# Eight attention tiles normed and the attention weights cast inside the first FFN's last gate and up; a rearranged head; one GpSimd product for four scaled identities

**Profiler page.** One profiled execution on the slowest core, in us unless ns is written; L12 is line 12 of the kernel. 1 busy time (PEld: TensorE's weight loads), 2 busy tenths in 40 slices (PEclk: granted clock), 3 DMA queues, 4 the chain that ended last, 5 costly groups with the idle time before them and its releaser, 6 DMA issues.

```text
span 1816.4 us, 23775 instructions; the slowest of 8 cores (1801.2 to 1816.4 us)
## 1 busy us (share of the span) xinstructions
PE 1709.1 (94%) x8180; PEld 782.0 (43%) x8344; DVE 675.7 (37%) x1081; ACT 514.0 (28%) x754; POOL 348.7 (19%) x567
## 2 busy tenths in 40 slices
PE   4788999999999899999999699989999999999998
PEld 2333344443444344444444344444444444444444
DVE  2247756667642223132132352363342231231111
ACT  3566646556531112022031011222221020120110
POOL 4899958763210000000001000000000000000000
PEclk9999999999999999999999899999999999999999
DMA  7767676754547420110202750243650210201101
GB/s 143 131 93 128 104 144 112 169 128 67 150 133 219 142 74 24 64 53 24 85 32 53 168 162 35 73 155 122 214 182 31 84 47 31 86 25 52 42 1 58
DMA packets 57300, 174.33 MB, mean 96 GB/s; under 512 B 7488, under 2 KB 7616, under 8 KB 56416
## 3 DMA queue, kind: packets, MB, share of 16 engines
q1 hardware_dynamic: 39312, 111.31, 19.3%
q0 software_dynamic: 10960, 36.31, 14.4%
q10 hardware_dynamic: 6912, 25.17, 3.5%
HBM read 175.52 MB, written 52.43 MB: 125 GB/s over the span
## 4 chain that ended last, share of the span: by engine, by line
PE 81%; DMA 8%; DVE 3%; issue 3%; ACT 2%; DVEq 1%; SPq 1%; POOL 1%; ACTq 0%; POOLq 0%
PE ps_s L568 35%; PE ps L655 16%; PE ps_s L461 5%; PE ps L538 4%; PE ps L473 4%; PE ps L767 3%; PE ps_s L724 3%; PE ps_s L503 3%; PE ps L695 2%; DMA xs<-xrm 2%; PE ps L683 2%; DMA ar<-xs 2%; DMA xin<-x 2%; PE ps_s L695 1%; PE ps_s L683 1%
## 5 line engine op out<-in xcount | busy, mean ns | idle before, releaser
L655 PE MATMUL ps<-wd,h 128*128 128x512 bf16 x1506 | 333.9, 381 | 4.9 <-DVE fxnt_b L1098 3.1
L568 PE MATMUL ps_s<-fxnt_b,wgu 128*128 128x512 bf16 x1503 | 331.2, 379 | 1.7
L785 ACT ACTIVATE gs<-ps_s 128x512 f32<-128x512 f32 x180 | 107.5, 597 | 746.9 <-PE ps_s L568 735.2
L1008 DVE TENSOR_TENSOR h<-gs,ps_s 128x512 bf16<-128x512 f32 x180 | 123.7, 687 | 439.0 <-ACT gs L785 438.7
L655 PEld LDWEIGHTS ps<-wd,h 128*128 128x128 bf16 x1536 | 150.7, 98 | 186.5 <-issue 7.5
L568 PEld LDWEIGHTS ps_s<-fxnt_b,wgu 128*128 128x128 bf16 x1536 | 150.1, 98 | 179.8
L1291 POOL TENSOR_SCALAR dg<-ident_s,convw 128x128 bf16<-128x128 bf16 x256 | 181.4, 722 | 15.1 <-DMA mask_s<-mask 15.1
L568 PE MATMUL ps_s<-xnt,wgu 128*128 128x512 bf16 x751 | 171.0, 383 | 4.6 <-DVE h L1008 3.5
L568 PE MATMUL ps_s<-fxnt_a,wgu 128*128 128x512 bf16 x751 | 165.7, 379 | 0.8
L1132 DVE SCALAR_TENSOR_TENSOR xr<-ps,xr 128x512 f32<-128x512 f32 x64 | 41.2, 686 | 255.0 <-PE ps L655 246.1
L461 PE MATMUL ps_s<-xnt,win 128*128 128x512 bf16 x503 | 126.5, 394 | 2.8 <-ACT xnt L799 1.2
(11 more groups left out here) (134 smaller groups left out, 1508.0 us busy)
## 6 DMA issues: line engine op xcount, KB each, us to landing
xr<-xs SPq DMA_DIRECT2D x60, 512.0 KB, 4.1
wgu<-wgu_c SPq DMA_DIRECT2D x48, 512.0 KB, 7.4
wgu_c<-wgu_i POOLq DMA_DIRECT2D x24, 512.0 KB, 7.4
wd<-wd_c SPq DMA_DIRECT2D x48, 256.0 KB, 7.2
win<-w_in POOLq DMA_DIRECT2D x32, 256.0 KB, 6.6
xrm<-x SPq DMA_DIRECT2D x32, 256.0 KB, 4.3
xs<-xrm SPq DMA_DIRECT2D x32, 256.0 KB, 4.1
xs<-xr ACTq DMA_DIRECT2D x16, 512.0 KB, 2.7
```

Of the source, the lines that this page charges most:

```text
L568: i = e.matmul(psb[2 * (hi % 2) + gu], wgu[f][hi][:, col:col + P], fxnt[f][c % 2][:, dj * 512:(dj + 1) * 512], start=(dj == 0), stop=(dj = ...
L655: i = e.matmul(psb[4 + 2 * (tt % 2) + half], hsb[f][hi][:, tt * P:(tt + 1) * P], wd[hi][:, half * 512:(half + 1) * 512], start=(hi == 0), ...
L785: e.activation(gsb(f, c, hi)[:], psb[2 * (hi % 2)], AF.Silu, scale=1.0 / 127.0).then_inc(f_silu, 1)
L1008: e.tensor_mul(hsb[f][hi][:], gsb(f, c, hi)[:], psb[2 * (hi % 2) + 1]).then_inc(f_h, 1)
```

**Timings so far.**

- time, median of 3 runs: 1812.07 us (1810.59 to 1814.63)
- profiled execution, its own time: 1818.38 us
- its span, slowest core (cores: 1801.2 to 1816.4): 1816.4 us
- TensorE busy: 1709.1 us (94%)
- VectorE, ScalarE, GpSimd busy: 675.7, 514.0, 348.7 us
- `dg` on GpSimd, L1291, 128x128 bf16: x256, 722 ns each, 181.4 us
- `y` on GpSimd, L1306, 128x512 bf16: x64, 1159 ns each, 74.2 us
- 90 to 136 us: TensorE, GpSimd busy: 40.00, 42.63 us of 46

**Reference program.**

```python
def hybrid(x):                                   # per core: L = 2048, D = 1024
    x = x + mamba(layernorm(x))
    x = x + ffn(layernorm(x))
    x = x + attn(layernorm(x))
    return x + ffn(layernorm(x))

def mamba(x):                                    # DI = 2048
    xc, z = split(x @ W_in)
    u = silu(causal_conv4(xc, conv_w))           # depthwise, 4 taps
    dt_raw, B_raw = split(u @ W_x)               # 16 + 16
    dt = clip(softplus(dt_raw @ W_dt + b_dt), 1e-4, 1)
    ys = scan(h = h * (1 - dt) + u * (B_raw @ W_Bp))
    return ((ys + D_param * u) * silu(z)) @ W_out

def attn(x):                                     # one head of 1024, Q = x
    K, V = split(x @ W.T)
    return x + softmax(causal(x @ K.T)) @ V

def ffn(x):                                      # hidden 3072, int weights / 127
    return (silu(x @ wg.T) * (x @ wu.T)) @ wd.T
```

**Patch.** Head: the constants go out on ScalarE's queue, the identity first and with a semaphore of its own; GpSimd's first weight loads wait for tile 1. Tiles 4 to 7 are loaded into the four first buffers again, with one inverse root for all four in step 12. GpSimd makes the four scaled identities with one product of broadcast views. `w_x` is padded to 64 columns instead of 128. First FFN, last chunk: tiles 0 to 7 of attention are normed, transposed and evacuated beside gate and up; the casts of `wt` start one by one as gate and up products are done with the space; only statistics and norms of tiles 8 to 11 remain beside the down products, and their transposes move into keys and values.

```diff
+def grid(view, off, outer, inner):
+    return bass.AP(view.tensor, view.offset + off,
+                   [list(view.ap[0]), [outer, 4], [inner, P]])
...
-    ln_at = {16 * k + 5 + 2 * tt: 4 * (k + 1) + tt for k in range(4) for tt in range(4)}
+    ln_at = {16 * k + 5 + 2 * tt: 4 * (k + 1) + tt for k in range(1, 4) for tt in range(4)}
...
 sp_program
-        e.dma_start(ident[:], ident_e[:]).then_inc(d_const, 16)
...
+        def load_hx(t):
+            e.wait_ge(m_xn, t - 3)
+            e.wait_ge(m_xcmm, t)
+            e.dma_start(hx[t % 4][:], x_ext[t * P:(t + 1) * P, :]).then_inc(d_hx[t % 4], 16)
...
-        for tt in range(4):
-            load_x(0, "ln", 4, tt)
+        for t in range(8):
+            load_x(0, "ln", NKF + t // 4, t % 4)
         for tt in range(3):
             load_x(0, "res", 3, tt)
         e.wait_ge(f_h, 4 * NH)
...
-        for t in range(4, 7):
+        for t in range(8, 11):
             load_a(t)
         load_x(0, "res", 3, 3)
-        for t in range(7, 12):
-            load_a(t)
+        load_a(11)
...
 pe_program, mamba steps
+            if n in (13, 14):
+                m_transpose(2 * n - 22)
+                m_transpose(2 * n - 21)
...
 pe_program, ffn
+                    if f == 0 and c == NKF - 1:
+                        if hi in (4, 9, 14, 19):
+                            g = hi // 5
+                            if g == 0:
+                                e.wait_ge(f_res, tile_of(f, c, 0))
+                            f_transpose(0, NKF + g // 2, g % 2)
...
-                    if f == 0 and c == 3 and tt >= 1:
-                        a_transpose(tt + 1)
...
 pe_program, attention
                 keys(c)
                 if c < 2:
+                    a_transpose(2 * c + 4)
+                values(c)
+                if c < 2:
                     a_transpose(2 * c + 5)
-                values(c)
-                if c == 0:
-                    a_transpose(6)
...
 act_program
+        def m_rstd4():
+            e.wait_ge(l_mv, 8)
+            e.wait_ge(m_xn, 4)
+            e.activation(lln[:, 0:4], blocks(lmv[:], 1, 2, 4, 1), AF.Ln, bias=eps[:, 0:1])
+            e.drain()
+            e.activation(lrs[:, 0:4], lln[:, 0:4], AF.Exp, scale=-0.5).then_inc(l_rs, 4)
...
+        e.dma_start(ident[:], ident_e[:]).then_inc(d_id, 16)
+        e.dma_start(convw[:], conv_wt[:]).then_inc(d_const, 16)
...
+            if n == 12:
+                m_rstd4()
...
+                        if hi in (1, 6, 11, 16):
+                            f_rstd(0, NKF + hi // 10, hi // 5 % 2)
...
 dve_program, mamba steps
+            if 8 <= n < 12:
+                m_stats(n - 4)
+            if n in (12, 13):
+                m_norm(2 * n - 20)
+                m_norm(2 * n - 19)
+            if n in (14, 15):
+                m_evac(2 * n - 24)
+                m_evac(2 * n - 23)
...
 dve_program, ffn
                     elif f == 0 and c == 3:
-                        if hi in (2, 10):
-                            h_stats(hi // 8)
-                        if hi in (5, 13):
-                            h_norm(hi // 8)
-                        if hi in (8, 16):
-                            f_evac(0, NKF, hi // 8 - 1)
+                        if hi in (0, 5, 10, 15):
+                            h_stats(hi // 5)
+                        if hi in (2, 7, 12, 17):
+                            h_norm(hi // 5)
+                        if hi in (5, 10, 15, 20):
+                            h_evac(hi // 5 - 1)
...
                 if f == 0 and c == 3:
-                    a_stats(2)
-                    a_norm(2)
                     residual(f, c, 0)
-                    a_stats(3)
-                    a_evac(2)
-                    a_norm(3)
+                    a_stats(4)
                     residual(f, c, 1)
-                    a_stats(4)
-                    a_evac(3)
                     a_norm(4)
+                    a_stats(5)
                     residual(f, c, 2)
-                    a_stats(5)
-                    a_evac(4)
-                    a_norm(5)
                     residual(f, c, 3)
...
 pool_program
-            for s in range(4):
-                i = e.tensor_scalar(dg[n % 2][:, s * P:(s + 1) * P], ident[:],
-                                    convw[:, 4 * ci + s:4 * ci + s + 1], None, op0=ALU.mult)
-            i.then_inc(m_diag, 1)
+            e.tensor_tensor(grid(dg[n % 2][:], 0, P, 1), grid(ident[:], 0, 0, 1),
+                            grid(convw[:], 4 * ci, 1, 0), op=ALU.mult).then_inc(m_diag, 1)
...
+        e.wait_ge(d_hx[1], 16)
         for j in range(3):
             load_win(j)
...
-        e.wait_ge(f_umm, 4 * NH)
         for halfw in range(2):
             for dj in range(ND):
                 if halfw == 1 and dj == 6:
                     e.wait_ge(f_dn, 16)
+                elif dj % 2 == 0:
+                    e.wait_ge(f_umm, 3 * NH + 4 * halfw + dj // 2 + 1)
                 e.dma_start(wt[halfw][:, dj * 1024:(dj + 1) * 1024],
```

More of the change, by code:

```diff
@@ L44, in build_nc @@
     conv_wt = nc.dram_tensor("conv_wt", [P, 64], F32, kind="ExternalInput")
-    w_x = nc.dram_tensor("w_x", [P, NCI * P], F32, kind="ExternalInput")
+    w_x = nc.dram_tensor("w_x", [P, NCI * 64], F32, kind="ExternalInput")
     w_dt = nc.dram_tensor("w_dt", [16, DI], F32, kind="ExternalInput")
@@ L101, in build_nc @@
     ta = sb("ta", F0 + 86016, 4 * 512, F32)
-    wx = sb("wx", F0 + 94208, 2048, BF16)
+    wx = sb("wx", F0 + 94208, NCI * 64, BF16)
     wout = sb("wout", F0 + 98304, 16384, BF16)
@@ L160, in S @@
         return nc.alloc_semaphore(name)
+    d_id = S("d_id")
     d_const, d_wx, d_wdb, d_wo = S("d_const"), S("d_wx"), S("d_wdb"), S("d_wo")
@@ L217, in build_nc @@
         for c in range(NKF):
-            if c + 1 < NKF + (f == 0):
+            if f == 0 and c == NKF - 1:
+                ring += [(0, "ln", NKF + h, tt) for h in range(2) for tt in range(4)]
+            elif c + 1 < NKF:
                 ring += [(f, "ln", c + 1, tt) for tt in range(4)]
@@ L233, in ln_of @@
     def ln_of(f, c, tt):
-        return tile_of(f, c, tt) - 4 + 4 * f
+        return tile_of(f, c, tt) - 4 + 8 * f
     def ln_group(f, c, gi):
-        return (f * NKF + c) * 2 + gi - 1 + 2 * f
+        return (f * NKF + c) * 2 + gi - 1 + 4 * f
     def gsb(f, c, hi):
@@ L312, in load_x @@
             src = xs1 if f == 0 else xs3
-            if c == NKF:
-                src, t = xs2, tt
+            if f == 0 and c >= NKF:
+                src, t = xs2, (c - NKF) * 4 + tt
                 e.wait_ge(d_fst[stored_at[t][0]], 16 * stored_at[t][1])
@@ L325, in load_a @@
         def load_a(t):
-            if t >= 7:
-                e.wait_ge(a_xn, t - 6)
+            if t >= 11:
+                e.wait_ge(a_xn, t - 10)
             e.dma_start(ar[t % 3][:], xs2[t * P:(t + 1) * P, :]).then_inc(d_ar[t % 3], 16)
@@ L335, in load_core @@
             e.dma_start(cr[q % 9][:], xs2[q * P:(q + 1) * P, :]).then_inc(d_cr[q % 9], 16)
-        for n in range(85):
+        for t in range(4, 8):
+            load_hx(t)
+        for n in range(16, 85):
             if n in out_at:
@@ L417, in sp_program @@
             load_core(q)
-        e.wait_ge(a_xn, NT - 4)
+        e.wait_ge(a_xn, NT - 8)
         for q in range(6, 9):
@@ L514, in xproj_mm @@
                     e.wait_ge(m_xpe, k)
-            i = e.matmul(psb[BXP], wx[:, ci * P:(ci + 1) * P],
+            i = e.matmul(psb[BXP][0:64, :], wx[:, ci * 64:(ci + 1) * 64],
                          u[:, (n % 20) * 512:(n % 20 + 1) * 512],
@@ L544, in m_transpose @@
             if t == 0:
-                e.wait_ge(d_const, 16 * 5)
+                e.wait_ge(d_id, 16)
             e.wait_ge(m_xn, t + 1)
-            if t >= 4:
+            if t >= 8:
                 e.wait_ge(m_xnt, t)
-            src = hxn[t] if t < 4 else xnb
-            bank = 3 + t if t < 4 else BTR
+            src = hxn[t % 4] if t < 8 else xnb
+            bank = BTR if t >= 8 else (3 + t if t < 4 else t)
             for dj in range(ND):
@@ L601, in f_transpose @@
                 e.wait_ge(f_xn, n + 1)
+                if f == 0 and c == NKF + 1:
+                    e.wait_ge(f_xnt, n - 3)
                 for dj in range(ND):
@@ L608, in a_transpose @@
             for t in (2 * g, 2 * g + 1):
-                e.wait_ge(a_xn, t - 3)
-                if t >= 6:
-                    e.wait_ge(a_xnt, t - 5)
+                e.wait_ge(a_xn, t - 7)
+                if t >= 10:
+                    e.wait_ge(a_xnt, t - 9)
                 else:
@@ L629, in ffn @@
                         out_group(25 + 2 * (hi - NB))
-                    if c + 1 < NKF + (f == 0) and hi in ((18, 22) if first else (7, 15)):
+                    if f == 0 and c == NKF - 1:
+                        if hi in (4, 9, 14, 19):
[3 more added lines that the diff above has]
+                            f_transpose(0, NKF + g // 2, g % 2)
+                    elif c + 1 < NKF and hi in ((18, 22) if first else (7, 15)):
```

(118 more changed lines are left out.)

11 lines of the change are left out of this document (4 added, 7 removed).

**Effect.** The edit saved 1.3% of the run time.

The changed kernel took 1789.48 us (median of 4 runs, 1786.59 to 1790.43) against 1812.75 us. The ratio is 0.9865, with a 95% interval of 0.9851 to 0.9879: 24.5 us faster by the ratio, where 44 us were forecast, and above the range of 1756 to 1785 us.

What follows compares the result with a forecast made beforehand. TensorE, 94% busy, was taken to bound the kernel, so only its idle time and low granted clock could give time back. The terms 21 + 5 + 12 + 6 = 44 us gave 1768 us, range 1756 to 1785 us.

Steps and rivals of the forecast that it cites:

- The end of the first FFN: Between 988 and 1073 us: 23 of 25 us of idle time and low clock back, less about 2 us for slower loads.
- The first product: In the head: with the identity on its own queue, the first product starts perhaps 5 us earlier than 24.54 us.
- Tiles 4 to 7 with one shared root: In the head: one shared root and four buffers leave a single stop in TensorE's waits, about 12 us back.
- GpSimd's relief in all steps: In the steady steps: one product of about 1159 ns replaces 4 x 722 ns on GpSimd, about 6 us gained.
- The way to a slower kernel: Repeated-operand product takes 5 us instead of 2.9; GpSimd paces 64 steps, some 64 us lost, 1832 us; slower had chance 0.03.

**Why the prediction was wrong in size.**

**The outcome and its main cause.** The kernel became faster, as forecast, but by 24.5 us (ratio 0.9865) and not by 44. Two things in the mamba steps kept back most of the rest: GpSimd's single product with two tensor inputs, beside which VectorE's scan and its sum (the scan, and the multiply-and-add behind it) take longer, and the product with `w_x` of 64 columns, which costs TensorE time at both changes of width. With both taken out of the changed kernel the ratio was 0.9779, or 40.1 us, 15.6 us more than the change gave. In that run GpSimd's product had one tensor input and left out taps 2 to 4 of the convolution, and `w_x` had 128 columns; it has the work of the change but not its values, so it measures the costs and is no kernel to use.

**The end of the first FFN, forecast at 21 us: right.** TensorE's idle time and its low clock from 988 to 1073 us are gone, at a granted clock of 1.00 where it had been 0.99, 0.83, 0.77 and 0.92. From the last mamba step to the first values the traces give 21.3 us. This part alone, put into the kernel before, gave 21.4 us there, and a ratio of 0.9898 (0.9871 to 0.9924), 18.5 us.

**The first product, forecast 5 us earlier: right.** The first evacuation behind it is 4.8 us earlier as the mean over the cores, and the first product itself 3.9 us on the slowest core.

**Tiles 4 to 7 with one shared root, forecast at 12 us: right in the idle time, and partly by luck in the total.** From step 0 to step 19 of the 85 mamba steps the kernel is 12.6 us shorter (all figures by steps are means over the cores). TensorE's idle time there fell from 14.4 to 2.9 us, 11.5 us less: 8.0 us less for ScalarE's `u`, and 3.5 us for the scaled identities, which it no longer waits for. Two waits for `u` are left of four, not the single stop that was forecast. Two terms that the prediction did not have nearly cancel: the granted clock rose from 0.946 to 1.000 and gave 4.1 us, and 17 narrow products took 3.6 us. No run has the buffers and the shared root alone, so what each of them gave is not shown.

**GpSimd's relief in all steps, forecast at 6 us: this step failed.** The prediction reasoned that GpSimd was 93% busy from 90 to 136 us, so that a shorter product would free the steady steps too. But in the kernel before none of TensorE's 22.6 us of idle time between steps 19 and 63 is a wait for the scaled identities; 18.8 us of it end with ScalarE's `u`. The product became as short as forecast (about 1159 ns forecast, 1069 measured), and the steps did not. With the four short products put back into the changed kernel these steps were 5.6 us shorter (419.3 against 424.9 us) and the whole took 1785.58 and 1786.68 us, a ratio of about 0.984 from these two executions. In place of a gain of 6 us there was a loss of 4 to 5 us, and that although the single product is worth 4.6 us by step 19, where VectorE runs no scans yet.

The cost left out is what VectorE does meanwhile. Its sum takes 0.75 us alone, 0.78 us beside the four short products, and 1.30 us beside the single one; its scan takes 1.28, 1.39 and 2.11 us (means over one core's instructions; for the scan, those that overlap with this product more than with GpSimd's other work). An operation of VectorE with an operand in PSUM did not change: `u` times the PSUM product stayed at 682 ns. The Trainium skill, "GPSIMD Engine Reference", Key points, says that GpSimd shares its SBUF interfaces with VectorE and contends with instructions that have two SBUF inputs. This case's scan and sum are such instructions, and the trace agrees. It could be seen before the change: there the scan took 2.00 us or more beside `y`, GpSimd's other product with two tensor inputs.

Of the 5.6 us, 2.6 us are TensorE's idle time and 3.4 us are its clock, which was granted less (6.4 us lost against 3.0 us with four products). The same shows in the timed executions of the two kernels (four and two): the mean granted clock of the cores cost 12.8 us of the whole time with the single product and 9.6 us with four. Why the clock was granted less is not shown.

With one longer product of one tensor input (1580 ns) the scan and sum were held less, and the kernel was 6.3 us faster than the change. Length is therefore not what costs. Whether it is the second input or the kind of operation is not told apart, since both changed together, and `y` is of the same kind as the single product.

**The padding of `w_x` to 64 columns: it had no term, and should have had one.** TensorE's step without waits went from 2.81 to 3.03 us with it. Put into the kernel before alone, it cost 4.0 us (ratio 1.0022, 1.0011 to 1.0033); taken out of the change, it gave 6.9 us back; taken out where the one-input product holds VectorE less, 9.2 us. An estimate of 0.22 us for each of 64 steps, or 14 us, made from the traces before these runs, failed too, because many steps end with a wait for another engine that absorbs it: with 128 columns in the change TensorE's idle time between steps 19 and 63 rose from 20.3 to 28.0 us.

**The way to a slower kernel** that the prediction named, a product with a repeated operand that takes 5 us, did not come about: it took 1.07 us. The risk with GpSimd's product was in its neighbour's time, not in its own.

**What stays open.** 40.1 us with both costs removed are 4 us short of 44. The ratio's interval, 0.976 to 0.9798, is 36.6 to 43.5 us, and the traces give 42.8 us up to the second FFN's last gate, so these 4 us may be mostly noise. The one-input product still holds VectorE (sum 0.98 us against 0.75 us alone); what that costs is not shown.

**What to carry to other kernels.**

Before a busy engine is relieved, look whether the bounding engine waits for it at all: here TensorE waited for GpSimd's identities only in the first steps. A faster instruction on GpSimd is to be priced by what it does to VectorE's instructions on two SBUF operands at the same time; here a product of 1.07 us in place of four of 0.72 us made the steady steps 5.6 us longer. A matmul with 64 columns of weights between matmuls with 128 cost about 0.1 us at each change of width, so a narrow operand that saves no passes was better padded to full width. A cost of so many ns per step is an upper bound: multiply it only by the steps in which that engine really is last. And look at the granted clock of each stretch beside its idle time: here it gave 4.1 us in the head and took 1.7 us in the steady steps.

**What was not expected of the hardware.**

GpSimd's product of 512 bf16 elements took 1069 ns with two tensor inputs, the second one broadcast, and 1580 ns with one tensor input and a scalar per partition; the four products of 128 elements took 724 ns each. And one change of the weights' width from 128 to 64 columns and back cost TensorE 0.10 us ahead of the narrow product and 0.12 us behind it.
